# The first cross attention's weighing in three single-pass products, with the work around it moved between engines

**Profile.** One profiled execution on the slowest core, in us unless ns is written; L12 is line 12 of the kernel. 1 busy time (PEld: TensorE's weight loads), 2 busy tenths in 40 slices (PEclk: granted clock), 3 DMA queues, 4 the chain that ended last, 5 costly groups with the idle time before them and its releaser, 6 DMA issues.

```text
span 411.0 us, 7765 instructions; the slowest of 8 cores (408.7 to 411.0 us)
## 1 busy us (share of the span) xinstructions
PE 395.5 (96%) x2866; PEld 291.4 (71%) x2866; DVE 294.3 (72%) x770; ACT 247.8 (60%) x601; POOL 103.0 (25%) x177
## 2 busy tenths in 40 slices
PE   7999999999999999999999999999999999999984
PEld 4965757566666665755658879888988988776763
DVE  3577779777687888876673555778887888785274
ACT  4255477566865667477665364766967866466351
POOL 1124001030010200002920143344346346211032
PEclk9999999999999999999999999999999999999999
DMA  7961000031000000144510301000000023000010
GB/s 189 299 200 53 1 2 2 0 91 28 2 0 2 2 2 0 45 112 166 195 27 0 104 1 28 0 28 0 2 1 2 0 78 110 2 0 27 5 32 26
DMA packets 8342, 19.13 MB, mean 47 GB/s; under 512 B 1970, under 2 KB 3504, under 8 KB 7664
## 3 DMA queue, kind: packets, MB, share of 16 engines
q1 hardware_dynamic: 8304, 18.63, 15.3%
HBM read 17.73 MB, written 0.26 MB: 44 GB/s over the span
## 4 chain that ended last, share of the span: by engine, by line
PE 85%; DVE 6%; ACT 4%; POOL 1%; issue 1%; DMA 1%; POOLq 0%; SPq 0%; DVEq 0%
PE a_ps_o L865 16%; PE a_ps_s L770 16%; PE a_ps_s L843 13%; PE t_ps_w L1469 7%; PE t_ps_a L265 6%; PE t_ps_c L1491 5%; PE a_ps_s L325 2%; PE t_ps_c L1537 2%; PE t_ps_w L1478 2%; PE a_ps_s L797 2%; PE t_ps_h L1517 1%; PE l_ps L2177 1%; ACT a_probs L964 1%; PE l_ps L2213 1%; PE t_ps_x L1397 1%
## 5 line engine op out<-in xcount | busy, mean ns | idle before, releaser
L964 ACT ACTIVATE a_probs<-a_probs,a_negmax 128x1024 f32<-128x1024 f32 (+7 forms) x128 | 97.9, 766 | 61.2 <-DVE a_negmax L1024 60.5
L1024 DVE CUSTOM_DVE_ANT_0 a_probs<-a_ps_s,a_hide 128x1024 f32<-128x1024 f32 (+7 forms) x128 | 88.7, 753 | 11.8 <-PE a_ps_s L843 11.7
L865 PE MATMUL a_ps_o<-a_probs,a_v_s 128*32 128x512 f32 (+3 forms) x768 | 70.8, 491 | 0.6 <-DVE a_v_s L1038 0.6
L843 PE MATMUL a_ps_s<-a_qs,a_ks 64*128 64x512 f32 (+3 forms) x576 | 59.4, 351 | 1.0 <-DVE a_negmax L1024 0.5
L843 PEld LDWEIGHTS a_ps_s<-a_qs,a_ks 64*128 64x128 f32 x576 | 46.4, 185 | 19.5 <-issue 14.6
L865 PEld LDWEIGHTS a_ps_o<-a_probs,a_v_s 128*32 128x32 f32 x768 | 20.2, 109 | 31.7 <-issue 27.2
L1658 ACT ACTIVATE t_pr<-t_ps_w,t_mx 128x78 f32<-128x78 f32 x128 | 28.5, 373 | 5.8 <-DVE t_mx L1783 5.8
L265 PE MATMUL t_ps_a<-k_wc,t_heads 128*128 128x256 f32 x128 | 30.2, 381 | 0.0
L1491 PE MATMUL t_ps_c<-k_vw,t_pt 128*128 128x256 f32 (+1 forms) x120 | 26.9, 379 | 0.0
L1976 POOL TENSOR_TENSOR t_pr<-t_pr,t_rsm 128x624 f32<-128x624 f32 x16 | 19.3, 1229 | 27.8 <-DVE t_rsm L1793 27.8
L265 PEld LDWEIGHTS t_ps_a<-k_wc,t_heads 128*128 128x128 f32 x128 | 23.7, 190 | 2.6
(11 more groups left out here) (258 smaller groups left out, 809.0 us busy)
## 6 DMA issues: line engine op xcount, KB each, us to landing
x_wkv<-in_wkv SPq DMA_DIRECT2D x3, 768.0 KB, 6.8
a_w<-in_a_w SPq DMA_DIRECT2D x8, 256.0 KB, 7.6
x_wkv<-in_w_t SPq DMA_DIRECT2D x2, 1024.0 KB, 11.5
a_xt<-in_xt SPq DMA_DIRECT2D x4, 256.0 KB, 5.3
a_wv<-in_a_wv SPq DMA_DIRECT2D x4, 256.0 KB, 7.1
x_wq_t<-in_wq_t SPq DMA_DIRECT2D x1, 1024.0 KB, 6.5
x_wout<-in_wout SPq DMA_DIRECT2D x1, 1024.0 KB, 9.7
k_wc<-in_wc SPq DMA_DIRECT2D x1, 1024.0 KB, 12.6
```

The source lines that it names most:

```text
L843: mm = pe.matmul(ps_s[:, h, at:at + hi - lo], ks[rows, m % 2, a, keys], qs[m % 2][rows, b, lo:hi], start=(a, b) == (0, 0), stop=a == 1)
L865: mm = pe.matmul(ps_o[rows, lo:hi], v_s[:, i % 2, k, rows], probs[:, i % 2, c // 2, at:at + hi - lo], start=j == 0, stop=last)
L964: nc.scalar.activation(probs[:, i % 2, h, lo:lo + n], probs[:, i % 2, h, lo:lo + n], ACT.Exp, bias=negmax[:, m % 2, j, h:h + 1], scale=-1. ...
L1024: nc.vector.tensor_tensor_reduce(probs[:, i % 2, h, lo:lo + n], ps_s[:, h, lo:lo + n], hide[:, 0:n], -DH ** -0.5, 3.4e38, ALU.add, ALU.min ...
```

**Starting point.**

| | before |
|---|---|
| measured, median of 3 runs | 413.76 us (413.01 to 414.52) |
| the profiled execution's own time | 412.95 us |
| its span on the slowest core | 411.0 us (cores 408.7 to 411.0) |
| granted TensorE clock | 0.996 to 1.000 on every core |
| busy: TensorE, VectorE, ScalarE, GpSimd | 96%, 72%, 60%, 25% of the span |
| from 285 to 300 us: TensorE, VectorE, ScalarE, GpSimd busy | 15.00, 13.11, 11.22, 6.16 of 15 us |

**Computes.**

```python
def _L0_xattn_ref(x, context, mask, g_norm, null_kv, Wq, Wkv, Wout, g_out):
    x = layer_norm(x, g_norm)
    q, (k, v) = x @ Wq, split(context @ Wkv)       # 16 heads of 64; one null key and value in front: 78 keys
    sim = einsum('bhid,bhjd->bhij', q * sqrt_scale, k * sqrt_scale)
    attn = softmax(sim, axis=-1)
    out = einsum('bhij,bhjd->bhid', attn, v)
    return layer_norm(out @ Wout, g_out)

x = _layernorm(x + _L0_attn_ref(x, ...))           # stage before
x = _layernorm(x + _L0_xattn_ref(x, ctx_768, ...)) # the change acts here
x = _layernorm(x + _L0_ffn_ref(x, ...))            # int8 feed forward, in the same loop
```

**Change tried.** The weighing takes three products for each of the 10 blocks: rest of the probabilities x high values, high x rest of the values, high x high. Operands are `F32R`. The values' rests (`vw0_lo`) are made once by VectorE, from the PSUM bank that ScalarE has rounded. The probabilities' rests are made for every tile by VectorE (`probs_low`), from `ps_w` and ScalarE's rounded copy, and only then does `pt_out` count: TensorE waits for it before the next tile's scores and, bank by bank, before weighing. ScalarE's exponentials of the first 8 heads write their row sums with `accum_out`, so VectorE adds up only the other 8 heads. The scaling that makes `x1` moves from VectorE to GpSimd. `pt` keeps its size: its two places for alternate tiles become high and rest of one tile.

```diff
     IN_UNIT = (2, 4, 6)
     IN_TURNS = IN_UNIT[1]
     IN_BLOCK = IN_UNIT[-1]
-    SPLIT = [kind == "w" for kind, _ in ITEMS]
-    BY_DVE = [kind == "w" or kind != "vw" and n % 2 == 0 for n, (kind, _) in enumerate(ITEMS)]
+    SPLIT = [kind in ("w", "vw") for kind, _ in ITEMS]
+    BY_DVE = [kind in ("w", "vw") or n % 2 == 0 for n, (kind, _) in enumerate(ITEMS)]
 
     def __init__(self, nc, t, keep, given, base):
         self.nc, self.keep, self.given = nc, keep, given
...
 
     def split_of(self, n):
 
-        pairs, e = self.pairs_of_weights(self.ITEMS[n][1])
+        kind, i = self.ITEMS[n]
+        if kind == "vw":
+            rows = self.BLK[i][1]
+            return self.keep.vw0[0:rows, 0, i, :], self.vw0_lo[0:rows, i, :], self.bank(n)[0:rows, 0:D], 1.0
+        pairs, e = self.pairs_of_weights(i)
         cols = slice(pairs[0] * self.COLS2, (pairs[-1] + 1) * self.COLS2)
-        return self.keep.wk0[:, 0, e, cols], self.wk0_lo[:, 0, e, cols], self.bank(n)[:, 0:2 * self.COLS2]
+        return self.keep.wk0[:, 0, e, cols], self.wk0_lo[:, 0, e, cols], self.bank(n)[:, 0:2 * self.COLS2], DH ** -0.5
 
     def vector(self, dve, lo, hi):
         for n in range(lo, hi):
             if not self.BY_DVE[n]:
                 continue
             if self.SPLIT[n]:
-                high, low, of = self.split_of(n)
+                high, low, of, scale = self.split_of(n)
                 dve.wait_ge(self.high, sum(self.SPLIT[:n + 1]))
-                ins = self.nc.vector.scalar_tensor_tensor(low, of, DH ** -0.5, high, ALU.mult, ALU.subtract)
+                ins = self.nc.vector.scalar_tensor_tensor(low, of, scale, high, ALU.mult, ALU.subtract)
             else:
                 dve.wait_ge(self.made, n + 1)
                 ins = self.spread(dve, self.nc.vector.tensor_copy, n)
...
         for n in range(lo, hi):
             if self.SPLIT[n]:
                 act.wait_ge(self.made, n + 1)
-                high, _, of = self.split_of(n)
-                self.nc.scalar.mul(high, of, DH ** -0.5).then_inc(self.high, 1)
-            elif self.ITEMS[n][0] == "vw":
-                act.wait_ge(self.made, n + 1)
-                i = self.ITEMS[n][1]
-                rows = self.BLK[i][1]
-                self.nc.scalar.copy(self.keep.vw0[0:rows, 0, i, :], self.bank(n)[0:rows, 0:D]).then_inc(self.by_a, 1)
+                high, _, of, scale = self.split_of(n)
+                self.nc.scalar.mul(high, of, scale).then_inc(self.high, 1)
             elif not self.BY_DVE[n]:
                 act.wait_ge(self.made, n + 1)
                 self.spread(act, self.nc.scalar.copy, n).then_inc(self.by_a, 1)
...
         xb_end = early.at
         pr = early.sb("t0_pr", [P, W0])
         pt_place = early.at
-        pt = early.sb("t0_pt", [P, 2, len(BLK), P])
+        pt = early.sb("t0_pt", [P, 2, len(BLK), P], F32R)
         cn_place = early.at
         cn = early.sb("t0_cn", [P, D])
         nt = early.sb("t0_nt", [P, 2, DC, P], F32R)
...
         early.sb("t0_rest", [P, 4 * D * DC])
         mean = early.sb("t0_mean", [P, P])
         staged = Room(nc, early.at, start.wk0_lo_place)
+        start.vw0_lo = Room(nc, early.at, start.wk0_lo_place).sb("t0_vw0_lo", [P, len(BLK), D], F32R)
         tail = Kept()
         heads = Room(nc, start.top, end)
...
 
             def weigh(n, t):
 
-                pe.wait_ge(pt_out, n * NW + NW)
                 if n == 0:
                     start.taken(pe, start.N - 1)
                 if 0 < n < NT - 2:
                     pe.wait_ge(normed[CN], n)
                 if FORWARD - WEIGH <= n < NT - 2:
                     pe.wait_ge(res3, n - 1)
+                mm_first = True
                 for i, (c, w) in enumerate(BLK):
-                    mm = pe.matmul(cross(n), pt[0:w, t % 2, i, :], keep.vw0[0:w, n // (NT // B), i, :],
-                                   start=i == 0, stop=i == len(BLK) - 1)
+                    if i % PER == 0:
+                        pe.wait_ge(pt_out, n * NW + i // PER + 1)
+                    for low, values in ((0, keep.vw0[0:w, 0, i, :]), (0, start.vw0_lo[0:w, i, :]), (1, keep.vw0[0:w, 0, i, :])):
+                        mm = pe.matmul(cross(n), pt[0:w, low, i, :], values, start=i == 0 and mm_first,
+                                       stop=low == 1 and i == len(BLK) - 1)
+                        mm_first = False
                 mm.then_inc(o_s, 1)
 
             def turn_x2(n, t):
...
                     if i == 0 and n > 0:
                         act.wait_ge(ptp, n * NW)
                     for k in range(heads):
+                        total = dict(accum_out=sm[:, t, h + k:h + k + 1]) if h + k < HH else {}
                         ins = nc.scalar.activation(pr[:, (h + k) * J0:(h + k + 1) * J0], ps[:, k * J0:(k + 1) * J0],
-                                                   ACT.Exp, bias=mx[:, t, h + k:h + k + 1])
+                                                   ACT.Exp, bias=mx[:, t, h + k:h + k + 1], **total)
                     ins.then_inc(expd, 1)
 
             def hidden_values(n, t):
...
                     full = [w for c, w in mine if w == P]
                     if full:
                         at = i * PER
-                        ins = nc.scalar.copy(pt[:, t % 2, at:at + len(full), :].rearrange("p i n -> p (i n)"), ps_w[:, i, 0:len(full) * P])
+                        ins = nc.scalar.copy(pt[:, 0, at:at + len(full), :].rearrange("p i n -> p (i n)"), ps_w[:, i, 0:len(full) * P])
                     if len(full) < len(mine):
                         last = mine[-1][1]
                         at = i * PER + len(full)
-                        ins = nc.scalar.copy(pt[0:last, t % 2, at, :], ps_w[0:last, i, len(full) * P:(len(full) + 1) * P])
-                    ins.then_inc(pt_out, 1)
+                        ins = nc.scalar.copy(pt[0:last, 0, at, :], ps_w[0:last, i, len(full) * P:(len(full) + 1) * P])
+                    ins.then_inc(pt_high, 1)
 
             def values_out(n, t):
                 values_taken(act, n)
...
                 dve.wait_ge(res1, n + 1)
                 norm_stats(X1N, n, t, r[:, t, :])
 
-            def x1_of(n, t):
+            def shift_of(n, t):
 
                 dve.wait_ge(rstd_s[X1N], n + 1)
                 nc.vector.tensor_scalar(shift[:, t, :], mv[:, X1N, t, 0:1], rstd[:, QN, t, :], -1.0, ALU.mult, ALU.mult).then_inc(shifted, 1)
-                norm_apply(X1N, n, t, r[:, t, :], x1[:, t, :])
 
             def queries_low(n, t):
...
                     nc.vector.tensor_reduce(mx[:, t, h:h + heads], ps.rearrange("p (h j) -> p h j", j=J0), AX.X, ALU.max,
                                             negate=True).then_inc(mx_s, 1)
 
+            def probs_low(n, t, i):
+
+                dve.wait_ge(pt_high, n * NW + i + 1)
+                mine = BLK[i * PER:(i + 1) * PER]
+                full = sum(w == P for c, w in mine)
+                at = i * PER
+                ins = nc.vector.tensor_tensor(pt[:, 1, at:at + full, :].rearrange("p i n -> p (i n)"), ps_w[:, i, 0:full * P],
+                                              pt[:, 0, at:at + full, :].rearrange("p i n -> p (i n)"), ALU.subtract)
+                if full < len(mine):
+                    last, at = mine[-1][1], at + full
+                    ins = nc.vector.tensor_tensor(pt[0:last, 1, at, :], ps_w[0:last, i, full * P:(full + 1) * P], pt[0:last, 0, at, :], ALU.subtract)
+                ins.then_inc(pt_out, 1)
+
             def soft_sum(n, t, half):
 
                 dve.wait_ge(expd, n * NW + 2 + half)
                 heads = slice(half * HH, (half + 1) * HH)
-                nc.vector.tensor_reduce(sm[:, t, heads], pr[:, half * HH * J0:(half + 1) * HH * J0].rearrange("p (h j) -> p h j", j=J0),
-                                        AX.X, ALU.add).then_inc(sum_s, 1)
-                dve.wait_ge(sum_s, n * 2 + half + 1)
+                if half:
+                    nc.vector.tensor_reduce(sm[:, t, heads], pr[:, half * HH * J0:(half + 1) * HH * J0].rearrange("p (h j) -> p h j", j=J0),
+                                            AX.X, ALU.add).then_inc(sum_s, 1)
+                    dve.wait_ge(sum_s, n + 1)
                 nc.vector.reciprocal(rsm[:, t, heads], sm[:, t, heads]).then_inc(rsum_s, 1)
 
             def cross_stats(n, t):
...
             def residual_2(n, t):
                 dve.wait_ge(rstd_s[CN], n + 1)
                 dve.wait_ge(normed[CN], n + 1)
+                dve.wait_ge(normed[X1N], n + 1)
                 nc.vector.scalar_tensor_tensor(r[:, t, :], cn[:], rstd[:, CN, t, :], x1[:, t, :], ALU.mult, ALU.add).then_inc(x2pre, 1)
 
             def x2_stats(n, t):
...
                 if u == 0:
                     start.vector(dve, start.IN_BLOCK, start.N_VW)
                     at(residual_1, 0)
-                    at(x1_of, 0)
+                    start.vector(dve, first, first + 2)
+                    at(shift_of, 0)
+                    start.vector(dve, first + 2, first + 4)
```

(29 more changed lines are left out.)

**Outcome.** The kernel now needs 1.1% more time.

The change makes the kernel about 1.1% slower: 417.72 us, median of 11 runs, against 414.25 us for the kernel before in the same comparison. The ratio is 1.0111, with a 95% interval from 1.009 to 1.0133, or about +4.6 us.

A forecast was written before the change was run, and what follows sets the result against it. TensorE paced turns at 16.0 us before; VectorE's chain would close the loop at 17 to 18. Five turns +7.5, last tile +1.5, 2 to 3 given back: 413.8 + 6.5 = 420 us, range 409 to 428.

The forecast's parts named there:

- TensorE's saving: Weighing on TensorE: 30 products take about 3.6 us instead of 4.32, about 0.7 us a turn, about 5 us over eight tiles.
- VectorE closes the loop: Token pipeline: VectorE's chain, waiting for ScalarE's last exponential, sets the turn at 17 to 18 us instead of TensorE at 15.3.
- The late turn: Some five full turns of the token pipeline lengthen by 1.5 us each, +7.5 us in all.
- eight accumulator reads: ScalarE's exponentials, 3.57 us for 16: eight reads at 187 ns add 1.5 us, which VectorE's remaining sum waits for.
- the trade of one half of the sum against the reads: Softmax sums: VectorE loses one half, 0.80 us, while ScalarE's accumulator reads add 1.5 us of latency.
- The early turns: First turns, where VectorE has room: with the shorter weighing they give back 2 to 3 us.
- The last tile: End of the token pipeline: the last tile adds about 1.5 us for its exponentials and rests.

**Why the prediction was right in its direction and too high in its size.**

**The main cause.** VectorE's rests of the probabilities, about 1.6 us of its time a tile from start to start, lengthen a loop that does not contain TensorE: VectorE's fixed order from the last head sum of one tile to the first maximum of the next, 12.04 us, and then ScalarE's exponentials, 4.3 us. With the rests left out and everything else of the change kept, late turns fell from 16.4 to 15.4 us, TensorE was busy nearly all through them (15.32 of 15.37 us in one), and the kernel took 410.5 us, 0.9944 of the kernel before (0.9922 to 0.9967); with them it takes 1.0111.

**TensorE's saving: right in size, worth almost nothing.** About 0.7 us a tile was forecast for the shorter weighing; 0.59 us was measured (3.73 instead of 4.32). With the weighing put back to four passes and the rests still made, late turns stayed at 16.42 us and the ratio was 1.0119 against 1.0111. In the late turns the saved time only became waiting, 1.0 us in front of the scores instead of 0.24; about 0.8 us of it counted, behind the last scores.

**VectorE closes the loop: right.** The forecast was that TensorE's pace ends and that VectorE's chain, with ScalarE's exponentials in it, sets the turn. It does, although VectorE is busy only 83% of a turn. The wait in front of the scores, which the trace names, is not itself the cost in the late turns: with the scores freed from it, TensorE waited 0.84 us at a later step and the late turns got no shorter (16.64 to 16.78 us, of which 0.23 us come from a VectorE step that took longer there).

**The late turn: mis-sized.** Forecast were +1.5 us a turn, measured +0.4 to +0.5. The forecast counted eight accumulator reads at their recorded 0.187 us each, 1.5 us in all. A read overlaps its exponential, so that a pair starts every 0.30 us instead of one every 0.22: 0.7 us in all. And the trade of one half of the sum against the reads was worth nothing: with both sums given back to VectorE and no accumulators the ratio was 1.0115, unchanged. Two late turns fell by 0.14 and 0.18 us there, as the 0.8 us of sum takes the place of VectorE's 0.9 us wait for ScalarE, and two rose by 0.20 and 0.54.

**The early turns: wrong sign.** They were to give back 2 to 3 us together with the shorter weighing, since VectorE has room there. They lost 2.35 us in three turns, and another 0.38 in front of the first scores, where TensorE waits for a GpSimd step that now stands behind the moved scaling; the forecast had nothing there. Room on VectorE does not help where the path is a chain: turned probabilities, ScalarE's copy, VectorE's rest, next scores. With the scores freed from the rests the first two turns went back from 13.56 and 13.52 to 12.86 and 13.01 us (12.73 and 12.93 before); the third kept most of its loss.

**The last tile** was to add 1.5 us and added nothing: its weighing ends 0.78 us later, but from its scores to the end of the program it is 72.7 us before and after. The sum of the forecast, 7.5 for the late turns + 1.5 - 2.5 = 6.5 us, stands against 1.9 + 0 + 2.35 + 0.4 = about 4.6 us in the trace, which is also what the ratio gives: two terms too large by 7.1 us together, one of the wrong sign and one missing, 5.2 us together. That 420 us came so near the 417.72 measured is luck: these errors cancel.

**What to carry to other kernels.**

When one engine's work is made shorter by giving another engine a step between its stages, follow the other engine's order around one whole turn and add the waits it already has; its busy share does not show that loop. Then ask of each step that is moved whether it lies where the receiver or giver waits anyway: 0.8 us of sum taken off VectorE where it waits anyway was worth nothing, 0.4 us taken from a place without a wait was worth 0.3 us a turn. The same step, given to GpSimd, delayed another step of GpSimd by enough to cost 0.38 us once. A gap in the trace names the step that came last, not always the one that costs: take the wait away while keeping the work, and see whether the turn gets shorter.

**What was not expected of the hardware.**

An accumulator read behind an exponential of 128 x 78 adds about 0.08 us, not the 0.19 us of its record. With the rests computed from two operands in SBUF instead of one in SBUF and one in PSUM, GpSimd's scaling beside them took 2.05 instead of 1.23 us and VectorE's next step 0.70 instead of 0.47 us, while the rests' own records kept their length (1.28 us for the two large ones).
